# Slot layer: normalisation moved into the expert output loop, last recurrent cells in freed accumulator banks, the ternary layer's normalisation and update rearranged around them

**Trace summary.** How to read it: one execution, slowest core, us unless ns; L and a number is a source line. 1 busy time by engine, 2 the same in 40 slices (tenths; PEclk the granted TensorE clock), 3 DMA queues, 4 the chain that set the end, 5 groups by cost and what they waited for, 6 DMA issues and landing times.

```text
span 916.4 us, 14680 instructions
## 1 busy us (share of the span) xinstructions
PE 797.6 (87%) x5825; PEld 498.8 (54%) x5833; DVE 621.2 (68%) x980; ACT 569.1 (62%) x984; POOL 289.9 (32%) x253
## 2 busy tenths in 40 slices
PE   6999999998967888999849989977998968888776
PEld 3676677775424454455449555544677844444322
DVE  4986766673567676398685688857775156777476
ACT  4997979895736766445543444536586646666473
POOL 1344333332467775440040321047930030000013
PEclk9999999999979999999959998977999989999888
DMA  7300000006100001010000000060000000000001
GB/s 262 105 27 24 22 22 25 24 25 96 26 15 21 20 22 33 27 31 1 1 0 2 1 0 1 1 232 0 1 2 1 1 0 1 0 1 0 1 0 46
DMA packets 13140, 25.69 MB, mean 28 GB/s; under 512 B 3592, under 2 KB 5264, under 8 KB 12816
## 3 DMA queue, kind: packets, MB, share of 16 engines
q1 hardware_dynamic: 8976, 16.36, 6.2%
q0 software_dynamic: 4096, 8.40, 3.3%
HBM read 23.69 MB, written 1.05 MB: 27 GB/s over the span
## 4 chain that ended last, share of the span: by engine, by line
PE 59%; DVE 20%; ACT 12%; issue 4%; POOL 3%; another core or an unknown queue 1%; DMA 0%; SPq 0%; DVEq 0%; POOLq 0%; ACTq 0%
PE ps L376 9%; PE ps L409 9%; PE ps L963 6%; PE ps L1129 3%; PE ps L1517 2%; PE ps L682 2%; DVE big L1248 2%; PE ps L1487 2%; ACT big L1222 1%; PE ps L1096 1%; POOL big L810 1%; PE ps L1674 1%; POOL pe L1070 1%; PE ps L699 1%; PE ps L557 1%
## 5 line engine op out<-in xcount | busy, mean ns | idle before, releaser
L1070 POOL DMA_INDIRECT pe<-in_rpe,idx x128 | 136.7, 1068 | 190.9 <-PE ps L409 98.7
L457 DVE TENSOR_TENSOR big<-l1f_w,big 128x512 f16<-128x512 f32 x128 | 87.2, 692 | 42.9 <-ACT big L443 40.0
L442 ACT ACTIVATE l1f_w<-ps,wcols 128x512 f32<-128x512 f32 x128 | 90.2, 704 | 15.6 <-PE ps L376 15.1
L376 PE MATMUL ps<-vx,big 128*128 128x512 f16 x384 | 92.1, 391 | 3.8 <-DVE vx L237 3.4
L409 PEld LDWEIGHTS ps<-big 128*128 128x128 f16 x1536 | 88.4, 98 | 8.4 <-DVE big L457 1.3
L409 PE MATMUL ps<-big 128*128 128x128 f16 x1536 | 91.0, 219 | 0.9 <-DVE big L457 0.9
L443 ACT ACTIVATE big<-ps,wcols 128x512 f16<-128x512 f32 x128 | 90.8, 709 | 0.0
L376 PEld LDWEIGHTS ps<-vx,big 128*128 128x128 f16 x384 | 38.0, 101 | 53.0 <-issue 14.3
L963 PE MATMUL ps<-nT,l1f_w 128*128 128x512 f32 x128 | 57.6, 592 | 0.0
L869 ACT ACTIVATE big<-ps 128x1024 f32<-128x1024 f32 x32 | 32.7, 1023 | 38.4 <-PE ps L679 31.5
L1783 POOL TENSOR_TENSOR big<-l1f_w,big 128x512 f16<-128x512 f32 x8 | 10.6, 1333 | 138.4 <-ACT big L1820 138.4
(11 more groups left out here) (359 smaller groups left out, 1837.1 us busy)
## 6 DMA issues: line engine op xcount, KB each, us to landing
big<-in_l0x_w SPq DMA_DIRECT2D x16, 256.0 KB, 6.5
pe<-in_l2f_w SPq DMA_DIRECT2D x16, 256.0 KB, 6.6
pe<-in_rpe,idx POOLq DMA_INDIRECT x128
cT<-in_cT SPq DMA_DIRECT2D x1, 1024.0 KB, 7.3
l1f_w<-in_l1f_w SPq DMA_DIRECT2D x1, 1024.0 KB, 4.9
vx<-in_ctok SPq DMA_DIRECT2D x1, 1024.0 KB, 16.8
out_xT<-xT SPq DMA_DIRECT2D x4, 256.0 KB, 2.2
xT<-in_xT SPq DMA_DIRECT2D x1, 768.0 KB, 7.7
```

What stands on the lines that cost most here:

```text
L376: mm = te.matmul(bank(f), w16[:, e, a, f * 128:(f + 1) * 128], x16[:, c, b, :], start=(n == 0), stop=(n == 2))
L442: act.activation(h32[:, f, :], bank(f), ACT.Relu, bias=b, scale=1 / W_UP)
L457: dve.tensor_tensor(h16[:, k % 2, 1, f, :], h32[:, f, :], h16[:, k % 2, 0, f, :], SUB).then_inc(M0["lo"], 1)
L1070: pool.indirect_dma_start(out=pe[:, v * D:(v + 1) * D], out_offset=None, in_=ins["rpe"], in_offset=bass.IndirectOffsetOnAxis(ap=idx[:, v:v ...
```

**Timings so far.**

| what | value |
|---|---|
| median of three runs | 920.7 us |
| the profiled execution's own time | 918.2 us |
| span of its trace | 916.4 us |
| granted TensorE clock, mean | 0.944 |
| PE, DVE, ACT, POOL busy | 797.6, 621.2, 569.1, 289.9 us |
| last output product of the experts to the first slot score | 726.3 to 735.9 us |
| slot halves up to the last cell's PE work | 735.9 to 872.7 us |
| first gelu of layer 7 | 887.9 us |

**Task.**

```python
x = x + tanh(g_ffn[2]) * experts(layernorm(x))        # layer 5
x = x + tanh(g_xattn[3]) * slots(layernorm(x), ctx)   # layer 6
x = x + tanh(g_ffn[3]) * ffn(layernorm(x))            # layer 7

def slots(s, P):
    Pn = rmsnorm(P, input_norm_w)
    k, v = Pn @ Wk.T, Pn @ Wv.T
    for _ in range(3):
        q = rmsnorm(s, slot_norm_w) @ Wq.T
        a = softmax(q @ k.T * d ** -0.5, axis=-2)
        a = a / (sum(a, axis=-1) + eps)
        u = a @ v
        r = sigmoid(u @ Wir + s @ Whr + b)
        z = sigmoid(u @ Wiz + s @ Whz + b)
        n = tanh(u @ Win + bi + r * (s @ Whn + bh))
        s = (1 - z) * n + z * s
    return s

def ffn(x):                                           # T() gives w in -1, 0, 1
    return gelu(x @ T(W1).T + b1) @ T(W2).T + b2      # 128 -> 512 -> 128
```

**Modification.**

- The norm of layer 6 runs inside the loop that forms the experts' output: chunks 0 to 2 get their centring and averaging products between the loop's iterations, chunk 3 after it. The table set for Ln and Exp is loaded before the loop. The two reductions for the ternary thresholds stand before it too.
- In the last half, the slot products of the gates go first, into banks 0, 1, 4 and 5, without waiting for the update `u`; the candidate products use the banks of their own chunks.
- In the last two halves the residual takes its share in two parts: gate x z x old slots when z is there, and gate x (1 - z) x n when n is there. The slots themselves are no longer formed there.
- The norm of layer 7 for chunks 0 and 1 starts with the last cells; chunks 2 and 3 follow. The first products of layer 7 wait for two normalised chunks in place of four.
- In layer 7, ACT writes the high part of three tiles of four (before: two), VectorE subtracts all low parts, GpSimd none; the down product starts tile by tile; the bias times the gate is added to `xT` early and the update is one VectorE instruction (before: two).

```diff
+        def dve_parts7(dve, c):
+            dve_normed(dve, 7, c, bank(c))
+            dve.wait_ge(s_norm, NCH * 7 + c + 1)
+            dve.tensor_copy(x16[:, c, 0, :], nT[:, cs(c)]).then_inc(s_hi, 1)
+            dve.wait_ge(s_hi, NCH + c + 1)
+            dve.tensor_tensor(x16[:, c, 1, :], nT[:, cs(c)], x16[:, c, 0, :], SUB).then_inc(s_lo, 1)
...
+                if n >= 7 and n % BC == 3:
+                    pe_cen(te, 6, (n - 7) // BC, bank(3 + (n - 7) // BC))
+                if n >= 9 and n % BC == 1:
+                    c = (n - 9) // BC
+                    if c:
+                        te.wait_ge(s_rstd, NCH * 6 + c)
+                    pe_var(te, 6, c, bank(7))
+            pe_cen(te, 6, NCH - 1, bank(3 + NCH - 1))
+            pe_var(te, 6, NCH - 1, bank(0))
...
+            act.preload_act_table_set(LN_EXP)
             for b in range(B):
                 act.wait_ge(M5["ytok_ps"], b + 1)
                 if b >= 8:
                     act.wait_ge(M5["out_ps"], b - 7)
                 act.activation(ytok[:, b % 8, :, :], ps[0:SW, 512 * (b % 3):512 * (b % 3) + ST * D].rearrange(
                     "p (t d) -> p t d", t=ST), ACT.Copy).then_inc(M5["ytok"], 1)
-            act.preload_act_table_set(LN_EXP)
+                if b >= 8 and b % BC == 0:
+                    act_square(act, 6, (b - 8) // BC, bank(3 + (b - 8) // BC))
+                if b >= 10 and b % BC == 2:
+                    act_rstd(act, link, 6, (b - 10) // BC, bank(7))
+            act_square(act, 6, 2, bank(5))
+            act_rstd(act, link, 6, 2, bank(7))
+            act_square(act, 6, 3, bank(6))
+            act_rstd(act, link, 6, 3, bank(0))
...
+            link(dve.tensor_scalar(minus_g6, gt[:, 6:7], -1.0, None, MUL))
+            link(dve.tensor_tensor(g_b2, gt[:, 7:8], col("l3f_b2"), MUL))
+            dve.tensor_tensor(lnw6, wcols[:, COL_AT["gru_bi"][0]:COL_AT["gru_bi"][0] + 2],
+                              wcols[:, COL_AT["gru_bh"][0]:COL_AT["gru_bh"][0] + 2], ADD)
+            loaded(dve, "l3")
+            dve.tensor_reduce(thr[:, 0:1], l3f_w[:, 0:F], AX, ADD, apply_absolute_value=True)
+            dve.tensor_reduce(thr[:, 1:2], l3f_w[:, F:2 * F], AX, ADD, apply_absolute_value=True).then_inc(F7["thr"], 1)
             for c in range(NCH):
                 dve.wait_ge(M5["out_ps"], (c + 1) * BC)
                 dve.scalar_tensor_tensor(xT[:, cs(c)], bank(3 + c), gt[:, 5:6], xT[:, cs(c)], MUL, ADD).then_inc(s_x, 1)
+                if c:
+                    dve_normed(dve, 6, c - 1, bank(3 + c - 1))
+            dve_normed(dve, 6, NCH - 1, bank(3 + NCH - 1))
...
+        minus_g6 = sm(2036, 1)
+        share = [pe[:, j * T:(j + 1) * T] for j in range(2)]
+        g_b2 = sm(2037, 1)
...
-            pe_norm(te, 6)
...
+                    else:
+                        te.wait_ge(s_norm, NCH * 6 + min(c + 2, NCH))
...
+                    te.wait_ge(s_rstd, NCH * 6 + 3)
...
+                if half == 2 * ITERS:
+                    pe_last_cell(te)
+                    continue
...
+        def pe_last_cell(te):
+            te.wait_ge(X6["t"], NCH * ITERS - 2)
+            for c in (2, 3):
+                for j in range(2):
+                    te.matmul(bank(4 * j + c - 2), gru_w[:, (3 + j) * D:(4 + j) * D], nT[:, cs(c)], start=True, stop=False)
+            for c in (2, 3):
+                te.wait_ge(X6["u"], NCH * (ITERS - 1) + c + 1)
+                for j in range(2):
+                    mm = te.matmul(bank(4 * j + c - 2), gru_w[:, j * D:(j + 1) * D], buf[2][:, cs(c)], start=False, stop=True)
+                mm.then_inc(X6["rz_ps"], 1)
+            for c in (2, 3):
+                te.matmul(bank(c), gru_w[:, 2 * D:3 * D], buf[2][:, cs(c)], start=True, stop=True)
+                te.matmul(bank(4 + c), gru_w[:, 5 * D:6 * D], nT[:, cs(c)], start=True, stop=True).then_inc(X6["g_ps"], 1)
+            te.wait_ge(X6["rz"], NCH * ITERS)
+            pe_cen(te, 7, 0, bank(0))
+            pe_cen(te, 7, 1, bank(1))
+            pe_var(te, 7, 0, bank(4))
+            pe_var(te, 7, 1, bank(5))
...
-            act_norm(act, link, 6)
...
+                    at = c - 2 if half == 2 * ITERS else c
+                    act.activation(buf[0][:, cs(c)], bank(at), ACT.Sigmoid, bias=lnw6[:, 0:1])
+                    act.activation(buf[1][:, cs(c)], bank(4 + at), ACT.Sigmoid, bias=lnw6[:, 1:2]).then_inc(X6["rz"], 1)
...
+                if half == 2 * ITERS:
+                    act_square(act, 7, 0, bank(0))
+                    act_square(act, 7, 1, bank(1))
...
+                if half >= 2 * ITERS - 1:
+                    for it, c in cell:
+                        dve.wait_ge(X6["rz"], NCH * it + c + 1)
+                        dve.tensor_scalar(share[0][:, cs(c)], buf[1][:, cs(c)], minus_g6, gt[:, 6:7], MUL, ADD)
+                        link(dve.scalar_tensor_tensor(share[1][:, cs(c)], buf[1][:, cs(c)], gt[:, 6:7], nT[:, cs(c)], MUL, MUL))
+                        link(dve.tensor_tensor(xT[:, cs(c)], xT[:, cs(c)], share[1][:, cs(c)], ADD))
...
-                for it, c in cell:
-                    bt = buf[3][:, cs(c)]
-                    dve.wait_ge(X6["n"], NCH * it + c + 1)
-
-                    link(dve.tensor_tensor(buf[2][:, cs(c)], nT[:, cs(c)], bt, SUB))
-                    link(dve.tensor_tensor(buf[2][:, cs(c)], buf[2][:, cs(c)], buf[1][:, cs(c)], MUL))
-                    dve.tensor_tensor(nT[:, cs(c)], bt, buf[2][:, cs(c)], ADD).then_inc(X6["slots"], 1)
-                    if it == ITERS - 1:
-                        dve.wait_ge(X6["slots"], NCH * it + c + 1)
-                        dve.scalar_tensor_tensor(xT[:, cs(c)], nT[:, cs(c)], gt[:, 6:7], xT[:, cs(c)], MUL, ADD).then_inc(s_x, 1)
...
+                if half >= 2 * ITERS - 1:
+                    for it, c in cell:
+                        dve.wait_ge(X6["n"], NCH * it + c + 1)
+                        link(dve.tensor_tensor(share[1][:, cs(c)], buf[3][:, cs(c)], share[0][:, cs(c)], MUL))
+                        dve.tensor_tensor(xT[:, cs(c)], xT[:, cs(c)], share[1][:, cs(c)], ADD).then_inc(s_x, 1)
+                else:
...
+        UP7 = (0, 1, 4, 5)
...
-            for c in range(NCH):
-                for f in range(FT // 2):
-                    pool.wait_ge(F7["act"], FT * c + f + 1)
-                    pool.tensor_tensor(h16[:, c % 2, 1, f, :], h32[:, f, :], h16[:, c % 2, 0, f, :], SUB).then_inc(F7["lo_pool"], 1)
+
+        def pe_up7(te, c):
+            te.wait_ge(s_lo, NCH + c + 1)
+            te.wait_ge(s_norm, NCH * 7 + 2)
+            for f in range(FT):
+                if c:
+                    te.wait_ge(F7["act"], FT * (c - 1) + f + 1)
+                for p in range(2):
+                    mm = te.matmul(bank(UP7[f]), tern[:, f * 128:(f + 1) * 128], x16[:, c, p, :], start=(p == 0), stop=(p == 1))
+                mm.then_inc(F7["up"], 1)
 
         def pe_layer7(te):
-            pe_norm(te, 7)
             te.wait_ge(F7["tern"], 1)
...
+            pe_cen(te, 7, 2, bank(2))
+            pe_cen(te, 7, 3, bank(3))
+            pe_var(te, 7, 2, bank(6))
+            pe_up7(te, 0)
+            pe_var(te, 7, 3, bank(7))
+            for k in range(NCH):
+                if k + 1 < NCH:
+                    pe_up7(te, k + 1)
+                te.wait_ge(s_rstd, NCH * 8)
+                if k >= 2:
+                    te.wait_ge(s_x, x_done(7, k - 2))
+                for f in range(FT):
+                    te.wait_ge(F7["lo"], FT * k + f + 1)
+                    for p in range(2):
+                        mm = te.matmul(bank(6 + k % 2), tern[:, F + f * D:F + (f + 1) * D], h16[:, k % 2, p, f, :],
+                                       start=(f == 0 and p == 0), stop=(f == FT - 1 and p == 1))
+                mm.then_inc(F7["down"], 1)
 
         def act_layer7(act, link):
-            act_norm(act, link, 7)
+            act_rstd(act, link, 7, 0, bank(4))
+            act_rstd(act, link, 7, 1, bank(5))
+            act_square(act, 7, 2, bank(2))
+            act_square(act, 7, 3, bank(3))
+            act_rstd(act, link, 7, 2, bank(6))
+            act_rstd(act, link, 7, 3, bank(7))
             for c in range(NCH):
                 for f in range(FT):
                     act.wait_ge(F7["up"], FT * c + f + 1)
                     if c:
-                        act.wait_ge(F7["lo_pool" if f < FT // 2 else "lo"], FT // 2 * (c - 1) + f % (FT // 2) + 1)
+                        act.wait_ge(F7["lo"], FT * (c - 1) + f + 1)
                     if c >= 2:
                         act.wait_ge(F7["down"], c - 1)
-                    ins_ = act.activation(h32[:, f, :], bank(f), ACT.Gelu, bias=col("l3f_b1", f))
-                    if f < FT // 2:
-                        ins_ = act.activation(h16[:, c % 2, 0, f, :], bank(f), ACT.Gelu, bias=col("l3f_b1", f))
+                    ins_ = act.activation(h32[:, f, :], bank(UP7[f]), ACT.Gelu, bias=col("l3f_b1", f))
+                    if f < FT - 1:
```

(51 more changed lines are left out.)

**Effect.** The edit saved 1.5% of the run time.

The changed kernel took 904.84 us (median of 8 runs, 904.2 to 907.35) against 919.6 us for the kernel before (8 runs, 917.05 to 921.45). The ratio is 0.9847, 95% interval 0.9829 to 0.9865. The profiled execution took 905.94 us, with a span of 904.0 us and a mean granted clock of 0.944, the same as before.

What follows compares the result with a forecast made beforehand. Where the change acts, the prediction took latency of chains over three engines, not one engine's work, as the bound. Gains of 1.5 + 5.4 + 6.6 = 13.5 us led from 920.7 to 907 us, range 902.5 to 912.5.

Steps and rivals of the forecast that it cites:

- Layer 7: First gelu to last update: 25.8 us becomes 19, 16.2 for ScalarE's evictions and 3 behind them; 6.6 us gained.
- The last cells: Up to the last tanh: four products instead of twelve run after `u`, clock stays up; tanh ends 5.4 us earlier.
- VectorE as the new limit of the last half: Last cells: three more VectorE instructions per chunk ahead of the candidate, about 2 us for each, become the limit.
- The norm of layer 6: Output loop to the slots' first Ln: loop grows about 5 us, only chunk 3's norm stays behind; 1.5 us gained.
- From the last tanh to the first gelu: Norm of layer 7 and its start: savings set against averaging behind the first up products; 12.8 us kept, nothing gained.
- The way it could have ended slower: Output loop waits and low clock between slot halves cost more than the gains: about 925 us; slower had chance 0.02.

**Why the prediction was right.**

**The main cause.** The forecast was 13.5 us, from 920.7 to 907 us. The median fell by 14.8 us, from 919.6 to 904.8 us. In the two traces, stretches between fixed marks shortened by 13.3 us in all, and no more than that is accounted for; the output loop's start alone scatters by several us from trace to trace. Two stretches carry it. Layer 7 lost 6.6 us, 5.4 of it behind ScalarE's last eviction, where eight slow down products and late low parts no longer stand between that and the last update. The last recurrent cells lost 4.9 us, because four of eight gate products left the path behind the update `u` (3.4 us) and the others run at full clock (2.4 us by the rows), less 1.6 us that went behind them.

**Layer 7: forecast 6.6 us, measured 6.62 us** (first gelu to last update 25.83 us before, 19.21 after; between 18.9 and 19.5 us in the four traces in which it was the same). The forecast was that ScalarE's evictions, seven per chunk 0.58 us apart, become the limit with 16.2 us, and that one cast, subtraction, short product and update add 3 us. That is what the trace shows: from the first gelu at 882.11 to the end of the last at 898.66 are 16.55 us, and 2.66 us follow. In between ScalarE waited 0.2 us (before: 4.2 us). What the forecast did not name is that two edits must come together: VectorE subtracts all low parts, where GpSimd took half, and the down product starts tile by tile, where it waited for its whole chunk. Lengths in the kernels with either, both or neither put back, in us:

| | first gelu to the end of the last | from there to the last update | sum |
|---|---|---|---|
| the changed kernel | 16.55 | 2.66 | 19.21 |
| low parts shared with GpSimd | 16.91 | 3.49 | 20.40 |
| down product waits for the chunk | 16.30 | 4.86 | 21.16 |
| both | 19.89 | 4.87 | 24.76 |
| the kernel before | 17.78 | 8.05 | 25.83 |

Either one put back costs 1.2 or 1.95 us; both cost 5.55 us, 2.4 more than their sum. The end is longer wherever the down product waits for the chunk; ScalarE's part is longer only with both. With GpSimd beside it VectorE's cast grew from 0.43 to 1.38 us, so the low parts came late; with the whole wait TensorE idled for them 3.2 us, ran the eight down products in 3.53 us at a granted clock of 0.52, and held up the next up products, so that ScalarE idled 3.4 us for these. With the sharing alone put back it waited 0.4 us for up products, with the whole wait alone not at all; in both kernels with the sharing it also waited 1.8 us for low parts. The sharing does not cost VectorE's contention alone: it also takes 4 of 28 evictions from ScalarE, and no run has the one without the other.

The kernel before needs 1.07 us more than the one with both put back, but that is 2.11 us less up to the last gelu and 3.18 us more behind it. There it ended so (start, length, engine, line):

```profile
905.61 1.31 DVE big L1829
906.94 0.69 DVE big L1830
908.00 0.70 DVE big L1830
908.80 3.37 PE ps L1805 x8
912.19 0.82 DVE big L1836
913.03 0.69 DVE xT L1837
```

Its last eight down products took 3.37 us at a granted clock of 0.66 (908 to 913 us), where the kernel with both has 1.90 us at 1.00, and its update is two instructions of 1.5 us in place of one of 0.75. The update and the early bias were not run by themselves, so it is not shown what they are worth.

The Trainium skill, SBUF — State Buffer, "Who interferes with whom", says that VectorE and GpSimd share one pair of ports, that a VectorE cast in a two-port mode contends for it, that an instruction with two SBUF inputs contends with a GpSimd instruction that reads SBUF, and that who comes second is blocked and not slowed. The trace agrees that both kinds suffer: a cast and a subtraction of two SBUF tiles took 1.38 and 1.53 us beside GpSimd, 0.43 and 0.69 us without. No row shows whether they were blocked or slowed.

**The last cells: forecast 5.4 us, measured 4.86 us.** The forecast was that four of twelve products leave the path behind `u`, that TensorE's clock stays up, and that VectorE's new instructions take some of it back; it gave no price to each of the three, so only their sum can be checked against it. The experiments have the prices. With the old order of products and the old banks put back, the stretch from the last slot score to the end of the last tanh grew by 5.12 us (33.41 to 38.53 us) and the kernel took 910.7 us, ratio 0.9934 to the kernel before. With the four slot products formed early but thrown away and made again, it grew by 3.42 us. So, against the old order in an otherwise changed kernel, 3.42 us are four products of 0.86 us taken out of the path behind `u`, and 1.70 us are the clock. Against the kernel before the shares are others, as its trace shows when it is cut at the gate products behind `u` (us):

| | last score to `u` | gate products | to the end of the last tanh | sum |
|---|---|---|---|---|
| the kernel before | 22.91 | 9.58 | 5.78 | 38.27 |
| old order, all else changed | 22.34 | 8.84 | 7.35 | 38.53 |
| the same, four products thrown away | 22.33 | 7.15 | 7.35 | 36.83 |
| the changed kernel | 22.35 | 3.7 | 7.35 | 33.41 |

In the kernel before the gate products ran so:

```profile
859.71 2.08 PE ps L1669 x2
861.78 1.71 PE ps L1670 x2
863.49 1.51 PE ps L1669 x2
865.00 0.86 PE ps L1670 x2
...
868.43 0.86 PE ps L1670 x2
```

TensorE had been idle for 4.4 us before `u`. Over 858.0 to 864.9 us its granted clock was 0.52, that is the 1.2 GHz level, and over 864.9 to 869 us it was 1.00, the 2.4 GHz level. With products filling the wait it was 1.00 throughout, and the same eight gate products took 7.15 us (with the four thrown away), so the low clock cost 9.58 - 7.15 = 2.4 us there. By the Trainium skill, TensorE: Matmul & The Clock Gate, "What's actually happening", the idle state is the half rate and activity releases it; the rows agree, with 0.86 us for a product at 1.00 and 1.71 us for one in the cold part before. The four terms are 0.6 us up to `u`, which no run explains, 2.4 us of clock and 3.4 us of products, less 1.6 us behind them.

**VectorE as the new limit of the last half.** Forecast, and seen in the trace: its three share instructions for chunk 3 end at 866.39 us, and the candidate of chunk 2 starts at 866.42, though its products had ended at about 864.4. The part behind the gate products is 7.35 us in all three kernels that have these instructions there and 5.78 us in the kernel before: they cost some 1.6 us. That is why the old order with all the rest of the change was no better than the kernel before in this stretch (38.53 and 38.27 us), though its clock was higher. No run moved these instructions, so this cost is read from the rows and not shown by an experiment.

**The norm of layer 6: forecast 1.5 us, measured 1.45 us.** The forecast was that six products lengthen the full output loop by about 5 us and that only chunk 3's norm is left behind it. With the norm put back behind the loop, output loop to first Ln took 29.15 us in place of 27.70. Five products of 0.86 us stand in the loop before its last output product, and the loop is 4.3 us longer (16.38 to 20.67 us); the sixth comes behind that. What is left is the wait for chunk 3's chain of three engines, 7.0 us in place of 12.8.

**From the last tanh to the first gelu: forecast 0, measured 0.74 us** (12.82 to 12.08 us; 11.8 to 12.4 us in the seven traces with the new arrangement). This was the term that was not worked out, but carried over from the kernel before. Starting chunks 0 and 1 early gave little. Two table loads of 1.28 us and ScalarE's serial Ln and Exp are still there, and the last chunk's averaging waits behind the first up products, as forecast.

**The way it could have ended slower**, waits in the output loop and a low clock between the slot halves, for about 925 us, did not come: the slot rounds took 98.07 us, against 97.69 us before, within the scatter of that stretch (96.4 to 98.1 us).

The sum of the forecast was 13.5 us and that of the stretches 13.3 us: the last cells were put 0.5 us too high, the norm of layer 7 with its start 0.7 us too low, and the slot rounds took 0.4 us more. That these nearly cancel is luck; each is small beside the two large terms, whose mechanisms were right.

**What to carry to other kernels.**

When a stage is a chain over several engines, price each edit by the stretch it shortens between two fixed marks of the trace, not by busy time: here busy time hardly moved on VectorE and ScalarE while 13 us went. Work that doesn't depend on the awaited value belongs into the wait ahead of it, where it can count twice, once as work off the path (3.4 us here) and once as clock (1.7 to 2.4 us). Where one in-order queue holds both the work that is waited for and the next stage's input, a late producer and a coarse wait can cost more together than one by one (5.55 us against 1.2 and 1.95): undo both before judging either.

**What the runs showed of the hardware that I had not expected.**

A contention that triples single instructions (0.43 to 1.38 us) cost only 1.2 us net over four chunks while the consumer could start tile by tile; ScalarE had four evictions of 0.58 us less to do there. The low clock was worth 1.70 us in the run with the old order, not the 3.5 us I had expected from it, and 2.4 us by the rows of the kernel before. In both, the last four of the eight gate products already ran at 0.86 us each again.
